# A four-layer graph network on one core: single chunks instead of pairs, a flat compare operand, and a bias added by matmul

## The chip, the cores and the metric

The kernel runs on one core of one Trainium2 chip. The metric is the time of one execution on the device in microseconds, as the median of three runs. The names used below are those of the engines: TensorE (PE in the profile, with its weight loads as PEld), VectorE (DVE), ScalarE (ACT), GpSimd (POOL) and SyncE (SP, whose queue appears as SPq).

## The reference

A graph of 12,500 nodes with 64 features each and 212,500 edges, sorted by their target node `dst`, passes through four residual layers. Ahead of each one the rows are normalized and clipped at zero.

```python
edge_index = jnp.stack([src, dst])
h = jnp.maximum(_layernorm(x, axis=-1), 0.0)
x = x + _L0_gnn_ref(h, edge_index, edge_attr_64, ...)     # messages from an MLP over the edges
h = jnp.maximum(_layernorm(x, axis=-1), 0.0)
x = x + _L1_gnn_ref(h, edge_matrix, ..., src, dst, edge_type_8)   # gated graph unit
h = jnp.maximum(_layernorm(x, axis=-1), 0.0)
x = x + _L2_gnn_ref(h, src, dst, edge_attr_8, ...)        # pair interactions
h = jnp.maximum(_layernorm(x, axis=-1), 0.0)
x = x + _L3_gnn_ref(h, edge_index, ...)                   # two SAGE convolutions

def _sage_conv(x, edge_index, W_l, b, W_r):
    src, dst = (edge_index[0], edge_index[1])
    msgs = x[src]
    agg = jax.ops.segment_sum(msgs, dst, num_segments=x.shape[0])
    cnt = jax.ops.segment_sum(jnp.ones((edge_index.shape[1],), x.dtype), dst, num_segments=x.shape[0])
    mean = agg / jnp.clip(cnt, 1.0)[:, None]
    return mean @ W_l + b + x @ W_r
```

## The kernel before

The edges are padded to 416 chunks of 512. A chunk is four blocks of 128 edges, and since edges are sorted by target, the targets of a chunk lie in a window of 64 nodes. A sum over edges is made on TensorE: for each block one matmul of the gathered rows with a one-hot matrix `sel` (edge by place in the window), whose result VectorE adds to `acc` at the window's place. Rows are gathered by GpSimd, one indirect DMA for each block of 128 edges (`gather`, and `gather_far` in the last layer), so four for each chunk.

The program has five stages, one after the other: edge phase 0 (layer 0), edge phase 1 (layer 1), edge phase 2 (layer 2), and two passes over the convolutions of layer 3 (`s_` = 0 and 1).

**Edge phase 1** runs 52 turns of 8 chunks. Beside the messages of layer 1 it builds the adjacency matrix that layer 3 will use. In each turn from the third on, 48 windows are built. A window is a product of two one-hot matrices: VectorE writes `hot_lo` (128 columns, line 1672) and `hot_hi` (392 columns, line 1674), both by comparing a row of whole numbers in fp16 with one number per partition; TensorE multiplies them (line 2372), and ScalarE moves two windows at a time to `staging` (line 2038). VectorE takes six windows behind each chunk (`build(u)`), so the two compares alternate six times. The operand of the wide compare is `iota_rows[:, :, 0:WIDE]`: seven strips of 56 numbers, each strip padded to 58. The operand of the narrow one is `iota_h`, 128 numbers in one piece. Between the compares `advance()` puts single steps of the gated unit's elementwise work. Other steps of VectorE in a turn are the indices of the next gathers (line 1336), the one-hot `sel` of a chunk (line 1315), the add to `acc` (line 1303) and `see_rows` (line 1685).

**The convolutions** are split by target. The first N0 = 8704 nodes are summed by a dense product with the adjacency matrix, in 17 blocks of 512 nodes (`dense`): for each block 98 matmuls of 128 output columns (line 2571) and 98 of 64 (line 2576, whose two halves of the output partitions alternate). The remaining nodes are summed by chunks, called "far": `gather_far` fetches them, `match_far` builds their `sel_c` (line 1791), `sum_far` multiplies (line 2518) and `add_far` adds to `acc` (line 1805). The first far chunk is C0 = 416 * 8704 // 12500 - MARGIN = 284, so NGC = 132 chunks are far, in turns of RING = 8 from the second turn on. The order on TensorE is written out by hand: `FAR_AT` and `STEPS` say at which of the 98 steps of a block a far sum or a piece of the node work is put. Before the change `sum_far` takes a pair of chunks at once, at steps 5, 29, 53 and 77: the two chunks lie side by side in `gat_c` and `sel_c`, one matmul of 128 by 128 makes the sums of both (the two cross terms beside them are not read), and `add_far` makes one add for each chunk.

Pass 0 also computes the hidden layer and the rows that pass 1 gathers, for 49 groups of 256 nodes: `turn_own`, `conv1` (lines 2475 and 2476), `turn_hid` and `conv2` (line 2493) on TensorE, `hidden` and `rows_q` on VectorE; the list `DONE` says behind which far add VectorE takes them. Dense turns 1 to 16 hold 45 of the groups. Pass 1 makes the output (`turn_sum`, `result`). The bias of the second convolution, `c2_b`, is added before pass 0 to all of `x` in one VectorE instruction (line 1866), from a copy that a DMA spread over the partitions (`b_out`).

GpSimd's far gathers run through a ring of GATS = 8 chunks; the one of chunk n waits until `far_summed` says that chunk n - 8 was summed.

Of the kernel before, what the change touches and what calls it, by code (L numbers as in the profile page):

```python
# [13 lines left out]
P128 = 128  # L14
D = 64
# [29 lines left out]
MARGIN = 5  # L45
# [8 lines left out]
def build_gnn(nc, t, out, n_nodes, chunks, np_nodes):  # L54
# [17 lines left out]
    C0 = CH * N0 // n_nodes - MARGIN  # L72
# [8 lines left out]
    assert NGC % 2 == 0  # L81
# [6 lines left out]
    with ctx:  # L88
# [137 lines left out]
        w_c2 = sb("w_c2", [H, 2 * D])  # L226
        bpart = sb("bpart", [3, H], BF16)
# [43 lines left out]
        ROWS = 7  # L271
        WIDE = CW // ROWS
        assert CW % ROWS == 0 and WIDE % 2 == 0 and IW == CW
        iota_h = spare[:, 0:P128 // 2].bitcast(FP16)
        iota_rows = spare[:, P128 // 2:P128 // 2 + ROWS * (WIDE + 2) // 2].bitcast(FP16).rearrange("p (r c) -> p r c", r=ROWS)
        S0 = P128 // 2 + ROWS * (WIDE + 2) // 2
        SPARE_2 = tT[:, 0, SN:GN]
# [6 lines left out]
        most_rows = SPARE_2[:, 0:SUB]  # L284
        assert S0 + P128 + 96 <= GN
# [23 lines left out]
        gat_c = gat_c.rearrange("p (a k h c) -> p a k h c", a=GATS // 2, k=TL, h=2)  # L309
        sel_c = free_c.rearrange("p (a k h c) -> p a k h c", a=AHEAD // 2, k=TL, h=2)  # L310
# [5 lines left out]

        bias_at = NB * D - D
        assert rel_at + NGC * TL // 2 <= bias_at
        b_out = zone[:, bias_at:bias_at + D]
# [259 lines left out]
        def far_at(s_, u):  # L579
            return bank(2 + far_slot(s_, u, 4) // 2)[:, SN:SN + 2 * W]  # L580
# [24 lines left out]
        def chunk_loop(eng, stages, kind=None, base_lag=0, per=1, nodes=None, side=()):  # L605
# [77 lines left out]
            
# [9 lines left out]
        N_CONSTS = 26  # L693
# [229 lines left out]
        def _(pool):  # L923
# [28 lines left out]
            for tile_, value in ((ones[:, :], 1.0), (ones_b[:, :], 1.0), (eps_c[:, :], EPS),  # L952
# [3 lines left out]
                                 (w_uv[D:D + 1, 0:D], 0.0)):  # L956
# [131 lines left out]
            def gather_far(s_, table):  # L1088

                for k in range(NGC):  # L1090
# [3 lines left out]
                    for n in range(TL):  # L1094
                        nc.gpsimd.indirect_dma_start(  # L1095
                            out=gat_c[:, number % GATS // 2, n, number % 2, :], out_offset=None, in_=table,
                            in_offset=bass.IndirectOffsetOnAxis(ap=src_i[:, (C0 + k) * TL + n:(C0 + k) * TL + n + 1], axis=0),
                        ).then_inc(far_in[number % GATS], 16)
# [10 lines left out]
        def _(dve):  # L1109
# [361 lines left out]
            nc.vector.tensor_copy(iota_h, wide_f[:, 0:P128])  # L1471
            nc.vector.tensor_copy(iota_rows[:, :, 0:WIDE], wide_f.rearrange("p (r c) -> p r c", r=ROWS))
# [131 lines left out]
            def adjacency(p):  # L1604
# [60 lines left out]
                def build(u):  # L1665

                    def hots(it):
                        if u == 0:
                            dve.wait_ge(codes_here, groups0 + it - 1)
                        for w in range(u * SW, (u + 1) * SW):  # L1670
# [3 lines left out]
                            nc.vector.tensor_scalar(hot_hi[w % HOTS][:, 0:CW], iota_rows[:, :, 0:WIDE], codes[:, GW + w:GW + w + 1], None, ALU.is_equal) \  # L1674
# [109 lines left out]
            def match_far(s_, i, u):  # L1784
# [6 lines left out]
                nc.vector.tensor_tensor(sel_c[:, far_slot(s_, u, AHEAD) // 2, :, u % 2, :], at_.unsqueeze(2).to_broadcast([P128, TL, W]),  # L1791
# [3 lines left out]
            def add_far(s_, i, u, base):  # L1795
# [6 lines left out]
                if not isinstance(number, int) or number > 0:  # L1802
                    dve.wait_ge(far_added, number)
                n = u % 2
                nc.vector.tensor_tensor(into, into, far_at(s_, u)[n * D:(n + 1) * D, n * W:(n + 1) * W], ALU.add) \
                    .then_inc(far_added, 1)
# [58 lines left out]
            dve.wait_ge(x_ahead, 32)  # L1865
            order(nc.vector.tensor_tensor(x[:, 0:NBS, :], x[:, 0:NBS, :], b_out.unsqueeze(1).to_broadcast([P128, NBS, D]), ALU.add))
# [9 lines left out]
        def _(act):  # L1876
# [213 lines left out]
            def take_far(s_, i, slot):  # L2090

                act.wait_ge(far_added, min(far_number(s_, i, 0), s_ * NGC + NGC) if isinstance(i, int) else far_number(s_, i, 0))
# [569 lines left out]
```

## Time and profile before

| what | value |
|---|---|
| median of 3 runs | 7510.69 us (7507.32 to 7513.45) |
| the profiled execution's own time | 7507.32 us |
| its span from the first to the last instruction | 7505.8 us |
| mean granted TensorE clock | 0.878 of full speed |
| busy shares of the span: PE, DVE, ACT, POOL | 87%, 67%, 41%, 66% |

In the trace edge phase 1 lies between about 1597 and 3810 us, edge phase 2 up to about 5996 us, pass 0 from there to about 6810 us and pass 1 to the end. A busy share over the whole span mixes these stages; what a change in one of them is worth has to be read from that stage alone. Full speed of TensorE's clock is 2.4 GHz, and the other level that the rows show is half of it.

### The profile page before, as it was taken

The page shows a single profiled execution, that of the slowest core. Times are in us where ns is not written, and L with a number is a line of the kernel's source. Part 1 is how long each engine was busy: PE and PEld are TensorE (multiplying, and loading weights), DVE is VectorE, ACT ScalarE, POOL GpSimd, SP SyncE. Part 2 cuts the span into 40 slices and gives each one's busy share as a digit, 9 for nine tenths or more (in the row PEclk, how much of TensorE's full clock was granted, in tenths as well). Part 3 has the DMA queues.
Part 4 walks back from the last instruction along what each step waited for, and adds up shares of the span by engine and source line. Part 5 has one row for each costly group of instructions (what it writes and reads, how often), then busy time and mean ns, then how long its engine had stood idle before and what let it go on. Part 6 is the DMA issues. An engine that isn't in the chain of part 4 may idle for free.

```text
span 7505.8 us, 162968 instructions
## 1 busy us (share of the span) xinstructions
PE 6560.9 (87%) x33736; PEld 3366.3 (45%) x33897; DVE 5042.8 (67%) x15841; ACT 3099.0 (41%) x5005; POOL 4973.2 (66%) x6116
## 2 busy tenths in 40 slices
PE   6999999966777787877769999999999899998998
PEld 4666666533333333333324444444444345554444
DVE  7777777657888888888756777777777733332222
ACT  5777777634555555555423333333333201110000
POOL 4445454347777777777757777777777467664776
PEclk9999999975666666666679999999999999998999
DMA  4333333332323232323322222222222266665665
GB/s 128 107 105 108 106 107 107 106 124 83 89 84 89 85 89 84 90 86 88 88 48 60 61 61 61 61 60 60 60 61 60 49 181 185 182 180 173 198 192 156
DMA packets 774389, 769.80 MB, mean 103 GB/s; under 512 B 242760, under 2 KB 585861, under 8 KB 774213
## 3 DMA queue, kind: packets, MB, share of 16 engines
q1 hardware_dynamic: 575701, 589.32, 25.4%
q0 software_dynamic: 148032, 161.25, 10.6%
q10 hardware_dynamic: 50544, 17.90, 1.0%
q8 instruction: 50, 0.82, 0.0%
q14 instruction: 62, 0.51, 0.0%
HBM read 581.44 MB, written 187.29 MB: 102 GB/s over the span
## 4 chain that ended last, share of the span: by engine, by line
PE 54%; DVE 11%; issue 11%; POOL 9%; SPq 8%; DVEq 2%; DMA 2%; ACT 2%; another core or an unknown queue 0%; ACTq 0%; POOLq 0%
PE ps L2571 7%; PE ps L2408 6%; PE ps L2216 6%; PE ps L2198 6%; PE ps L2223 5%; POOL zone L1055 5%; SPq L823 4%; PE ps L2576 4%; POOL zone L1095 4%; SPq L816 3%; PE ps L2400 3%; DVE zone L1388 2%; PE ps L2372 2%; PE ps L2214 2%; PE ps L2427 2%
## 5 line engine op out<-in xcount | busy, mean ns | idle before, releaser
L1055 POOL DMA_INDIRECT zone<-tab_msg,idx x1664 | 1639.0, 985 | 526.6 <-issue 453.2
L1055 POOL DMA_INDIRECT zone<-tab_u,idx x1664 | 1587.1, 954 | 601.5 <-issue 492.2
L2038 ACT ACTIVATE zone<-ps 128x792 fp8e4<-128x792 f32 x1200 | 966.5, 829 | 914.0 <-PE ps L2372 889.1
L1388 DVE TENSOR_TENSOR zone<-ps,zone 128x512 f32<-128x512 f32 x1664 | 1064.0, 686 | 370.2 <-PE ps L2400 235.0
L2372 PE MATMUL ps<-zone 128*128 128x396 bf16 x2400 | 930.2, 477 | 292.3 <-DVE zone L1674 153.8
L2198 PE MATMUL ps<-zone 128*128 128x64 f32 (+1 forms) x6656 | 832.2, 282 | 198.3 <-DMA zone<-tab_msg,idx 184.9
L1674 DVE TENSOR_SCALAR zone<-tT,zone 128x392 bf16<-128x392 f16 x2400 | 972.0, 405 | 0.0
L2198 PEld LDWEIGHTS ps<-zone 128*128 128x128 f32 (+1 forms) x6656 | 754.4, 196 | 343.5 <-issue 293.2
L2408 PE MATMUL ps<-zone,w_bas 128*64 128x512 f32 x3328 | 897.7, 618 | 0.0
L2571 PE MATMUL ps<-zone 128*128 128x512 fp8e4 x3332 | 819.4, 382 | 26.0 <-DMA zone<-adj 15.8
L1347 DVE SCALAR_TENSOR_TENSOR zone<-zone,ps 128x512 f32<-128x512 f32 x832 | 566.8, 687 | 269.0 <-ACT zone L1939 167.4
L2064 ACT ACTIVATE zone<-ps 64x512 f32<-64x512 f32 x832 | 491.7, 591 | 504.6 <-PE ps L2393 472.2
L1095 POOL DMA_INDIRECT zone<-tab_h,src_i x528 | 509.4, 965 | 201.8 <-issue 150.1
L1672 DVE TENSOR_SCALAR zone<-tT,zone 128x128 bf16<-128x128 f16 x2400 | 628.9, 262 | 3.6
L1937 ACT ACTIVATE zone<-ps 128x512 f32<-128x512 f32 x832 | 496.8, 597 | 281.5 <-PE ps L2223 227.4
L2372 PEld LDWEIGHTS ps<-zone 128*128 128x128 bf16 x2400 | 237.6, 111 | 834.2 <-ACT zone L2038 326.7
L1095 POOL DMA_INDIRECT zone<-tab_q,src_i x528 | 503.4, 953 | 160.9 <-issue 156.6
L2400 PE MATMUL ps<-zone 128*128 128x512 bf16 x1503 | 492.6, 385 | 127.7 <-DVE zone L1388 122.3
L1939 ACT ACTIVATE zone<-zone 128x512 f32<-128x512 f32 x832 | 524.4, 630 | 26.4
L2216 PE MATMUL ps<-w_l0m,zone 128*128 128x128 f32 x3328 | 481.9, 288 | 0.0
L2571 PEld LDWEIGHTS ps<-zone 128*128 128x128 bf16 x3332 | 306.6, 98 | 387.8 <-issue 110.1
L2223 PE MATMUL ps<-zone 128*128 128x512 f32 x832 | 449.7, 622 | 15.3 <-DVE zone L1325 14.5
(322 smaller groups left out, 8543.5 us busy)
## 6 DMA issues: line engine op xcount, KB each, us to landing
zone<-adj SPq DMA_DIRECT2D x238, 768.0 KB
adj<-zone SPq DMA_DIRECT2D x150, 784.0 KB
zone<-in_dst_row SPq DMA_DIRECT2D x832, 128.0 KB, 2.7
zone<-in_ea_T SPq DMA_DIRECT2D x416, 128.0 KB, 2.6
zone<-src_lin SPq DMA_DIRECT2D x2448, 0.5 KB
zone<-adj SPq DMA_DIRECT2D x34, 896.0 KB
tab_msg<-zone SPq DMA_DIRECT2D x104, 256.0 KB, 2.1
zone<-tab_msg,idx POOLq DMA_INDIRECT x1664
```

Source lines behind the costliest of these rows:

```text
L1055: nc.gpsimd.indirect_dma_start(out=gat(e, u)[:, k, :], out_offset=None, in_=table, in_offset=bass.IndirectOffsetOnAxis(ap=idx[:, u, k:k + ...
L1095: nc.gpsimd.indirect_dma_start(out=gat_c[:, number % GATS // 2, n, number % 2, :], out_offset=None, in_=table, in_offset=bass.IndirectOffs ...
L1388: nc.vector.tensor_tensor(zed[:, b % SL, :], bank(2 + b % 2), inter[:, u % 2, b % 2, :], ALU.mult) \
L1674: nc.vector.tensor_scalar(hot_hi[w % HOTS][:, 0:CW], iota_rows[:, :, 0:WIDE], codes[:, GW + w:GW + w + 1], None, ALU.is_equal) \
L2038: nc.scalar.activation(staging[m][:, :, at_ * 2 * WN:(at_ + 1) * 2 * WN].rearrange("p b (w d) -> p w b d", w=2), pair_[:, :, 0:CX].rearran ...
L2198: last = mm(bank(banks[u % len(banks)])[0:width, 0:W], values(u)[:, k, :], sel(e, u)[:, k, :], start=k == 0, stop=k == TL - 1)
L2216: last = mm(out_[:, k, :], hid1[:, u % 2, k * P128:(k + 1) * P128], w_l0m[:, :], start=False, stop=k == TL - 1)
L2223: mm(bank(u % 2), win[:, u % SL, :], mov[:, u % SL, :], start=True, stop=True).then_inc(mm1_done, 1)
L2372: mm(bank(4 + w % 4)[:, 0:CX], hot_lo[w % HOTS], hot_hi[w % HOTS], start=True, stop=True) \
L2400: mm(bank(2 + b % 2), pair[:, b, :], bas[:, u, :], start=True, stop=True).then_inc(bas_spread, 1)
L2408: mm(bank(4)[(b % 2) * D:(b % 2 + 1) * D, :], w_bas[:, b // 2, :], zed[:, b % SL, :], start=b < 2, stop=b >= NBAS - 2).then_inc(weighed, 1)
L2571: mm(bank(4 + even).rearrange("p (s d) -> p s d", d=SUB), xp(b, 0, 2 * D), a_buf(c)[:, :, b - CUTS[c], :], start=b == 0, stop=b == NBS - 1)
```

## The change

- **Single chunks.** `sum_far` takes one chunk: four matmuls of 64 by 64, alternating between the two halves of the output partitions, at every twelfth step (5, 17, 29, ...). `far_at` alternates between two places instead of the halves of two. `add_far` adds both halves, one behind the other, each waiting for the one before. `DONE` is shifted to fit.
- **One chunk fewer.** `C0` is computed with AHEAD = 4 in the place of MARGIN = 5, so that C0 = 285 and NGC = 131.
- **A flat operand.** The wide compare reads `iota_h[:, 0:CW]`, 392 numbers in one piece.
- **The bias by matmul.** `conv2` adds `b_c2` with a matmul of one partition (a row of ones by the bias row, its first 64 columns zero) on top of each of its two products. The add to all of `x` and its DMA are dropped; one small load and one small memset join those at the start.

```diff
-    C0 = CH * N0 // n_nodes - MARGIN
+    C0 = CH * N0 // n_nodes - AHEAD
...
         def far_at(s_, u):
-            return bank(2 + far_slot(s_, u, 4) // 2)[:, SN:SN + 2 * W]
+            return bank(2 + far_slot(s_, u, 2))[:, SN:SN + W]
...
+            (b_c2[:, D:2 * D], t["c2_b"]),
...
-            nc.vector.tensor_copy(iota_h, wide_f[:, 0:P128])
-            nc.vector.tensor_copy(iota_rows[:, :, 0:WIDE], wide_f.rearrange("p (r c) -> p r c", r=ROWS))
+            nc.vector.tensor_copy(iota_h, wide_f)
...
-                            nc.vector.tensor_scalar(hot_hi[w % HOTS][:, 0:CW], iota_rows[:, :, 0:WIDE], codes[:, GW + w:GW + w + 1], None, ALU.is_equal) \
+                            nc.vector.tensor_scalar(hot_hi[w % HOTS][:, 0:CW], iota_h[:, 0:CW], codes[:, GW + w:GW + w + 1], None, ALU.is_equal) \
...
-                if not isinstance(number, int) or number > 0:
-                    dve.wait_ge(far_added, number)
-                n = u % 2
-                nc.vector.tensor_tensor(into, into, far_at(s_, u)[n * D:(n + 1) * D, n * W:(n + 1) * W], ALU.add) \
-                    .then_inc(far_added, 1)
+                for n in range(2):
+                    if not isinstance(number, int) or 2 * number + n > 0:
+                        dve.wait_ge(far_added, number * 2 + n)
+                    nc.vector.tensor_tensor(into, into, far_at(s_, u)[n * D:(n + 1) * D, :], ALU.add).then_inc(far_added, 1)
...
-            DONE = {0: [(lambda i: hidden(i, 0), 1), (lambda i: rows_q(i, 0), 3), (lambda i: hidden(i, 1), 3), (lambda i: rows_q(i, 1), 5),
+            DONE = {0: [(lambda i: hidden(i, 0), 0), (lambda i: rows_q(i, 0), 2), (lambda i: hidden(i, 1), 3), (lambda i: rows_q(i, 1), 4),
                         (lambda i: hidden(i, 2), 5), (lambda i: rows_q(i, 2), 7)],
-                    1: [(lambda i: result(i, 0), 1), (lambda i: result(i, 1), 1), (lambda i: result(i, 2), 5)]}
+                    1: [(lambda i: result(i, 0), 0), (lambda i: result(i, 1), 1), (lambda i: result(i, 2), 4)]}
...
-            dve.wait_ge(x_ahead, 32)
-            order(nc.vector.tensor_tensor(x[:, 0:NBS, :], x[:, 0:NBS, :], b_out.unsqueeze(1).to_broadcast([P128, NBS, D]), ALU.add))
...
-            act.dma_start(b_out, t["c2_b"].to_broadcast([P128, D])).then_inc(x_ahead, 16)
...
-                    last = mm(bank(1)[:, cols], tT[:, 0, cols], w_c2[:, :], start=True, stop=True)
+                    mm(bank(1)[:, cols], tT[:, 0, cols], w_c2[:, :], start=True, stop=False)
+                    last = mm(bank(1)[:, cols], ones[0:1, :], b_c2[:, :], start=False, stop=True)
...
-                for n in range(2):
-                    pe.wait_ge(far_in[far_slot(s_, u + n, GATS)], far_value(P, s_, i, u + n))
-                    pe.sem_inc(pe_turn, 1)
-                pe.wait_ge(far_matched, number + 2)
+                pe.wait_ge(far_in[far_slot(s_, u, GATS)], far_value(P, s_, i, u))
+                pe.sem_inc(pe_turn, 1)
+                pe.wait_ge(far_matched, number + 1)
...
-                if not isinstance(number, int) or number >= 4:
-                    pe.wait_ge(far_added, number - 2)
+                if not isinstance(number, int) or number >= 2:
+                    pe.wait_ge(far_added, number * 2 - 2)
                     pe.sem_inc(pe_turn, 1)
                 for k in range(TL):
-                    last = mm(far_at(s_, u), gat_c[:, far_slot(s_, u, GATS) // 2, k, :, :].rearrange("p h c -> p (h c)"),
-                              sel_c[:, far_slot(s_, u, AHEAD) // 2, k, :, :].rearrange("p h c -> p (h c)"),
-                              start=k == 0, stop=k == TL - 1)
-                last.then_inc(far_summed, 2)
+                    last = mm(far_at(s_, u)[k % 2 * D:(k % 2 + 1) * D, :], gat_c[:, far_slot(s_, u, GATS), k, :],
+                              sel_c[:, far_slot(s_, u, AHEAD), k, :], start=k < 2, stop=k >= TL - 2)
+                last.then_inc(far_summed, 1)
...
-            FAR_AT = [(2 * v, at_b(5 + 24 * v)) for v in range(RING // 2)]
+            FAR_AT = [at_b(5 + 12 * u) for u in range(RING)]
```

## Rows read from the trace of the kernel before

**Rows 1.** Stretches: length, busy PE, PEld, DVE, ACT, POOL; granted clock, DMA share, GB/s.

```profile
2500.00:3000.00 500.00, 383.40 (x1595) 177.92 (x1596) 423.98 (x1961) 261.55 (x388) 382.13 (x387) 0.62 0.30 87
...
6100.00:6750.00 650.00, 649.22 (x3978) 343.10 (x3977) 208.38 (x651) 68.80 (x179) 457.10 (x480) 1.00 0.65 183
```

**Rows 2.** Groups by line, whole span: busy, mean ns, idle before.

```profile
L1055 POOL DMA_INDIRECT zone<-tab_msg,idx x1664 | 1639.0, 985 | 526.6 <-issue 453.2 <-DVE idx L1336 58.4 <-PE ps L2198 14.9
...
L1674 DVE TENSOR_SCALAR zone<-tT,zone 128x392 bf16<-128x392 f16 x2400 | 972.0, 405 | 0.0
...
L1672 DVE TENSOR_SCALAR zone<-tT,zone 128x128 bf16<-128x128 f16 x2400 | 628.9, 262 | 3.6
```

**Rows 3.** Timeline of edge phase 1 from 3000 us: start, duration, engine, line.

```profile
3000.11 1.45 POOL L1055 DMA_INDIRECT zone<-tab_msg,idx  x1 [0.30 <-issue]
3000.13 0.21 DVE L1685 TENSOR_TENSOR tT<-tT,zone 128x64 f32<-128x64 f32 x1
...
3000.33 0.41 DVE L1315 TENSOR_TENSOR zone<-rel,iota_w 128x256 f32<-128x256 f32 x1
...
3002.26 0.24 DVE L1672 TENSOR_SCALAR zone<-tT,zone 128x128 bf16<-128x128 f16 x1
3002.41 0.41 DVE L1674 TENSOR_SCALAR zone<-tT,zone 128x392 bf16<-128x392 f16 x1
...
3002.74 0.24 DVE L1672 TENSOR_SCALAR zone<-tT,zone 128x128 bf16<-128x128 f16 x1
...
3003.14 0.95 POOL L1055 DMA_INDIRECT zone<-tab_msg,idx  x1 [0.30 <-issue]
```

**Rows 4.** The same view from 1784 us.

```profile
1784.82 1.01 POOL L1055 DMA_INDIRECT zone<-tab_msg,idx  x1 [0.30 <-issue]
...
1785.26 0.23 DVE L1672 TENSOR_SCALAR zone<-tT,zone 128x128 bf16<-128x128 f16 x1
```

**Rows 5.** Chain of waits inside pass 0, 6100 to 6750 us, by line.

```profile
by line: PE ps L2571 48.7%; PE ps L2576 25.7%; PE ps L2518 8.0%; PE ps L2476 5.4%; PE ps L2475 5.4%; PE ps L2493 3.3%; PE ps L2485 1.8%; PE ps L2450 1.7%; issue 0.1%
```

**Rows 6.** Timeline of TensorE in one dense turn of pass 0.

```profile
6142.11 0.49 PE L2475 MATMUL ps<-w_c1l,zone 64*128 64x128 f32 x2
...
6143.68 1.89 PE L2571 MATMUL ps<-zone 128*128 128x512 fp8e4 x8
...
6148.78 1.05 PE L2518 MATMUL ps<-zone 128*128 128x128 f32 x8
6149.67 0.38 PE L2571 MATMUL ps<-zone 128*128 128x512 fp8e4 x1
6149.89 0.61 PE L2493 MATMUL ps<-w_c,tT 128*128 128x128 f32 x4
6150.33 1.46 PE L2571 MATMUL ps<-zone 128*128 128x512 fp8e4 x6
```

**Rows 7.** Timeline of TensorE: one sequence of dense steps in pass 1.

```profile
6904.39 2.76 PE L2571 MATMUL ps<-zone 128*128 128x512 fp8e4 x12
6907.08 1.49 PE L2576 MATMUL ps<-zone 128*64 128x512 fp8e4 x12
6908.50 1.25 PE L2571 MATMUL ps<-zone 128*128 128x512 fp8e4 x5
```

**Rows 8.** Timeline of the start of pass 0.

```profile
6038.61 0.63 PE L2530 MATMUL ps<-zone 128*64 128x64 f32 x8
...
6039.75 6.69 DVE L1866 TENSOR_TENSOR x_nodes<-x_nodes,zone 128x6272 f32<-128x6272 f32 x1
...
6040.59 6.67 POOL L1095 DMA_INDIRECT zone<-tab_h,src_i  x1 [0.30 <-issue]
...
6050.32 2.05 PE L2518 MATMUL ps<-zone 128*128 128x128 f32 x8 [8.67 <-DMA zone<-tab_h,src_i]
```

**Rows 9.** Timeline of the end of pass 1.

```profile
7487.86 0.94 POOL L1095 DMA_INDIRECT zone<-tab_q,src_i  x1 [0.30 <-issue]
7492.85 2.05 PE L2518 MATMUL ps<-zone 128*128 128x128 f32 x8 [11.08 <-DMA zone<-tab_q,src_i]
```

More of the change, by code:

```diff
@@ L44 @@
 AHEAD = 4
-MARGIN = 5
 GATS = 8
@@ L80, in build_gnn @@
     assert PIECES == 3 and GW % HOTS == 0 and WG * GW * WN >= N0
-    assert NGC % 2 == 0
     assert SLOT2_FROM >= 3 and SLOT2_FROM % 2 == 0 and JD % 2 == 1 and DENSE_TURNS == JD - 1 and n_nodes <= SG * SN
@@ L226, in build_gnn @@
         w_c2 = sb("w_c2", [H, 2 * D])
+        b_c2 = sb("b_c2", [1, 2 * D])
         bpart = sb("bpart", [3, H], BF16)
@@ L270, in build_gnn @@
         spare = tT[:, 1, :]
[L271 to L277, printed above, removed]
+        iota_h = spare[:, 0:IW // 2].bitcast(FP16)
+        S0 = IW // 2
         slot_f = spare[0:GW, S0:S0 + P128]
@@ L283, in build_gnn @@
         e0_list = spare[0:1, S0 + P128 + 32:S0 + P128 + 32 + GW].bitcast(I32)
-        most_rows = SPARE_2[:, 0:SUB]
-        assert S0 + P128 + 96 <= GN
+        most_rows = spare[:, S0 + P128 + 96:S0 + P128 + 96 + SUB]
+        assert S0 + P128 + 96 + SUB <= GN
         lo_f, code_f = (hT[0:GW, 0, SN + n * P128:SN + (n + 1) * P128] for n in range(2))
@@ L308, in build_gnn @@
                          ((2 * AW + 2 * TL * D, GATS * TL * D), (free_at[0], AHEAD * TL * W)))
-        gat_c = gat_c.rearrange("p (a k h c) -> p a k h c", a=GATS // 2, k=TL, h=2)
-        sel_c = free_c.rearrange("p (a k h c) -> p a k h c", a=AHEAD // 2, k=TL, h=2)
+        gat_c = gat_c.rearrange("p (s k c) -> p s k c", s=GATS, k=TL)
+        sel_c = free_c.rearrange("p (s k c) -> p s k c", s=AHEAD, k=TL)
         masked = free_c[:, 0:NGC * TL]
@@ L315, in build_gnn @@
         assert free_at[0] + AHEAD * TL * W <= at_zone and 1728 + SB * D <= 1920
-        bias_at = NB * D - D
-        assert rel_at + NGC * TL // 2 <= bias_at
-        b_out = zone[:, bias_at:bias_at + D]
         def xp(b, first, last):
@@ L692, in build_gnn @@
         ALL_LOADED = 16 * (len(LOADS) + 1)
-        N_CONSTS = 26
+        N_CONSTS = 27
         N_LATE = 3
@@ L955, in _ @@
                                  (w_ih[:, 3 * D:4 * D], 0.0), (w_hh[0:D, 2 * D:3 * D], 0.0),
-                                 (w_uv[D:D + 1, 0:D], 0.0)):
+                                 (w_uv[D:D + 1, 0:D], 0.0), (b_c2[:, 0:D], 0.0)):
                 const(nc.gpsimd.memset(tile_, value))
@@ L1095, in gather_far @@
                         nc.gpsimd.indirect_dma_start(
-                            out=gat_c[:, number % GATS // 2, n, number % 2, :], out_offset=None, in_=table,
+                            out=gat_c[:, number % GATS, n, :], out_offset=None, in_=table,
                             in_offset=bass.IndirectOffsetOnAxis(ap=src_i[:, (C0 + k) * TL + n:(C0 + k) * TL + n + 1], axis=0),
@@ L1790, in match_far @@
                 at_ = rel_g[:, k * TL:(k + 1) * TL] if isinstance(k, int) else rel_g[:, bass.ds(k * TL, TL)]
-                nc.vector.tensor_tensor(sel_c[:, far_slot(s_, u, AHEAD) // 2, :, u % 2, :], at_.unsqueeze(2).to_broadcast([P128, TL, W]),
+                nc.vector.tensor_tensor(sel_c[:, far_slot(s_, u, AHEAD)], at_.unsqueeze(2).to_broadcast([P128, TL, W]),
                                         iota_w[:, :].unsqueeze(1).to_broadcast([P128, TL, W]), ALU.is_equal) \
@@ L2090, in take_far @@
             def take_far(s_, i, slot):
-                act.wait_ge(far_added, min(far_number(s_, i, 0), s_ * NGC + NGC) if isinstance(i, int) else far_number(s_, i, 0))
+                act.wait_ge(far_added, min(far_number(s_, i, 0), s_ * NGC + NGC) * 2 if isinstance(i, int)
+                            else far_number(s_, i, 0) * 2)
                 act.sem_inc(act_turn, 1)
@@ L2548, in dense @@
                 for b in range(NBS):
-                    for u, at_ in FAR_AT:
+                    for u, at_ in enumerate(FAR_AT):
                         if at_ == b and u < chunks:
@@ L2589, in turn @@
                         return
-                    for u in range(0, chunks_in(i) if i == JD else 0, 2):
+                    for u in range(chunks_in(i) if i == JD else 0):
                         sum_far(s_, i, u)
```

## The prediction

> **What bounds the kernel now.** I read the busy time by stage first, since the shares of the whole span (TensorE 87%) hide three different limits. In pass 0 TensorE is busy 649 of 650 us at the full clock, but in edge phase 1 only 383 of 500, at a mean clock of 0.62 [rows 1]. The groups by line then tell what edge phase 1 waits for: each of the 1664 gathers takes 0.985 us, and GpSimd's idle time ahead of one is 526.6 / 1664 = 0.316 us, nearly all of it "issue" [rows 2]. So 32 gathers fill 32 x 1.301 = 41.6 us, and a turn lasts just that. An undisturbed gather costs 0.94 + 0.30 = 1.25 us [rows 9], or 40.0 us a turn: edge phase 1 is paced by GpSimd, and it pays 1.6 us a turn for something that lengthens gathers. VectorE, at 424 of 500 us, is close but second.
>
> For pass 0 I read the chain: it is TensorE from end to end, 0.1% "issue" [rows 5]. So whatever is added to TensorE there is paid in full. In pass 1 the end of the chain is a gather: the last one starts at 7487.86 and TensorE sits idle for 11.08 us until its rows land [rows 9]. Pass 1 ends with GpSimd, whose 528 gathers at 1.25 us make 660 us.
>
> **The flat operand.** The wide compare runs 2400 times in edge phase 1 at a mean of 405 ns where a single one shows 0.41 us; the narrow one has a mean of 262 where a single one shows 0.24 [rows 2, 3]. So the narrow one, with a flat operand, is held up now and then; the wide one, over seven strips, is not. And where the narrow one meets a gather at a bad moment the gather pays: one that starts 0.44 us into a gather makes it 1.01 us, while one inside another gather leaves it at 0.95 [rows 3, 4]. I read the flat form as one that shares something with GpSimd. After the change the wide compare has that form too.
>
> What it gives VectorE: its duration falls to somewhere between the narrow compare's 0.24 and its own 0.41. I take 0.30, so 2400 x 0.1 = 240 us of VectorE's time, all of it beside GpSimd's gathers, which set the pace; worth 0 to the end. If that cover were gone, so were this zero; that is the rival below.
>
> What it costs GpSimd: no row shows a wide flat compare. The bounds per gather are 0 (the 0.95 row) and +0.07 (the 1.01 row less 0.94), over some 1600 gathers with windows beside them: 0 to +112 us. Runs of compares (one pair per 0.48 us, [rows 3], 48 pairs a turn) fill 23 of 41.6 us, and only some moments in a gather are bad, so I take +0.02, nearer the lower end: **+33 us**.
>
> **The bias by matmul.** Per group `conv2` now takes 4 records of TensorE from 6149.89 to 6150.33: 0.44 us [rows 6]. It gets 4 more, which alone are another 0.44. But the new matmul has one partition and the product 128, and they alternate. `conv1` shows what alternating shapes cost: 64 and 65 partitions in turn, 8 records of the same 128 columns, 1.57 us from 6142.11 to 6143.68 where 8 x 0.11 would be 0.88 [rows 6]. Four changes of shape cost 0.69. The new `conv2` has four changes as well, so I take 1.57 - 0.44 = 1.13 us per group; the lower bound is 0.44, the upper `conv1`'s price once more for the groups behind the last dense turn, where the clock is lower, some 5 us in all. 49 groups x 1.13 = **+55 us** (22 to 60). Nothing covers it, since pass 0 has no idle time on TensorE [rows 1, 5].
>
> **What it removes.** The add to all of `x` takes VectorE 6.69 us, and the gather beside it takes 6.67 instead of 0.94. TensorE waits 8.67 us for those rows, and its first far sum then runs 2.05 us instead of 1.05, at the lower clock [rows 8, 6]. Without the add, the first chunk has landed and its `sel` is built about 1 us after TensorE gets to step 5. So 8.67 + 1.0 - 1 = **-9 us**. The small load and memset at the start go beside 30 others: 0.
>
> **Single chunks.** A pair costs TensorE 6148.78 to 6149.67 = 0.89 us, 0.445 a chunk [rows 6]. The nearest row to the new form is the small sum of 8 records at 64 by 64: 0.63 to its end, and by its 0.22 of latency about 0.46 of throughput [rows 8]. It stays in one half of the output partitions. The new sum alternates halves, as the 64-column dense steps do: 12 of them take 1.42 us, where 12 full ones take 2.69 (0.224 each), so two run at a time [rows 7]. With 0.224 x 6 = 1.34 the remaining 0.08 and the 0.1 on the way in are the price of changing shape, up to 0.2 in and out. That bounds a chunk by 0.23 + 0.2 = 0.43 (two at a time) and 0.46 + 0.2 = 0.66 (one at a time). I take 0.50, nearer the alternating form. In pass 0: 131 x 0.50 - 66 x 0.89 = **+7 us** (-2 to +28). In pass 1 a turn of TensorE grows by 8 x 0.055 = 0.4 us and stays below GpSimd's 40.0: 98 x 0.224 + 98 x 1.42 / 12 + 4 x 0.89 = 37.1 us now [rows 6, 7]. Worth 0 there.
>
> The second add on VectorE is 131 more instructions a pass, and in pass 0 it is busy 208 of 650 us [rows 1]: 0, while it keeps up. The new waits are met: the far sum at step 29 needs the adds of the chunk at step 5, over 8 us earlier. Only the last chunk of turn 17 is different: its sum waits for adds that are queued on VectorE behind the block sum, five instructions that I estimate at 0.7 us from L1315's 0.41 for half the columns [rows 3], and `turn_own` and `conv1` are queued behind it on TensorE. **+2 us** (0 to 4). The shifted `DONE` puts each piece behind an add that comes just before the step it waits for: 0.
>
> **One chunk fewer.** In pass 1 four gathers less: 4 x 1.25 = **-5 us**. In pass 0 it is in the sum above.
>
> **Sum.** 33 + 55 - 9 + 7 + 2 - 5 = +83 us, on the profiled execution's own 7507.3 (span 7505.8 plus 1.5), which is 3.4 us under the median of the runs. Forecast **7590 us**.
>
> **Rivals.**
> - *The compares hardly touch the gathers.* The 0.95 row with narrow compares inside speaks for it, the 1.01 row against. Then +50 us: 7558.
> - *The bias costs only its records.* The new weights are one row. Against it speaks that `conv1` pays at every change. Then 83 - 33 = +50: 7558; with the one above 7525.
> - *GpSimd is held through whole runs of compares.* Twelve flat compares follow one another without a gap. The gather of 1.45 us has two instructions of VectorE back to back beside it (L1685, then L1315, which ends at 3000.74), and is late by 0.51, just as long as they last [rows 3]. If a run of 6 x (0.48 - 0.10) = 2.3 us held it like that, each of 8 runs in 50 turns would cost over 1 us: +450 us, 8000. Against it: the narrow compares, flat as well, cost next to nothing. The Trainium skill (SBUF — State Buffer, Who interferes with whom) has it that whoever issues first gets the shared pair for the whole instruction and the other fully blocks. No row here has flat compares back to back.
> - *Faster: VectorE paces edge phase 1 after all.* If gathers are late only because VectorE's indices and one-hots come late or in bunches, 240 us less work on it lets GpSimd reach 40.0 us a turn: -1.6 x 52 = -83 us instead of +33, so -33: 7474. It decides from a gain of 65 us in edge phase 1 on. For it: VectorE is busy 85%, and the dearest gathers (1.45 us) lie where its work bunches. Against: 453 of the 527 us of idle time are "issue" [rows 2].
> - *TensorE takes the far sums one at a time*: +21 us on the forecast, 7611, and in pass 1 it then nears GpSimd's 40 us a turn.
>
> **How the numbers follow.** The forecast's case 0.55; compares without effect on gathers 0.17; cheap bias 0.08; far sums one at a time 0.08; runs that hold GpSimd 0.05; faster 0.04; other slips either way 0.03. All but the faster one end over 0.2% slower, and about 0.03 of the slips end within it; 0.2%, 15 us, is about what a measurement of this kernel can tell from no change. So slower 0.93, same 0.03, faster 0.04. The bounds add up to 7507 + (0 + 22 - 9 - 2 + 0 - 5) = 7513 and 7507 + (112 + 60 - 9 + 28 + 4 - 5) = 7697; not all fall to one side, so 7540 to 7660.
>
> **What would show it.** Edge phase 1: the wide compare near 0.30 us with a tail like the narrow one's, VectorE's busy time down by about 60 of 424 us in 500, gathers at a mean of 1.00 to 1.01 instead of 0.985, the phase 33 us longer. Pass 0: `conv2` 1.57 us from start to start, no idle time at its start, the far sum about 0.50, the pass some 55 us longer. Pass 1: 5 us shorter, its end still a gather. I am wrong if gathers in edge phase 1 become shorter, or if `conv2` stays under 1 us.

## The result

The changed kernel takes 7643.4 us (median of 4 runs, 7638.8 to 7652.5) against 7510.9 us of the kernel before on the same chip: a ratio of 1.0178, 95% interval 1.0161 to 1.0196. It is 133 us slower. The forecast was 7590 us, or +83, with a range up to 7660.

The first and the last gather of each stage divide the two traces alike. "Pass 0" runs here from its first gather to the first of pass 1, "pass 1" from there to the end. The two profiled executions have spans of 7505.8 and 7638.6 us, 132.8 us apart.

| us | before | changed | difference | forecast |
|---|---|---|---|---|
| edge phase 1, first to last gather | 2145.0 | 2227.6 | +82.6 | +33 |
| edge phase 2, first to last gather | 2123.4 | 2113.4 | -10.0 | 0 |
| pass 0 | 791.9 | 846.7 | +54.8 | +55 |
| pass 1 | 686.0 | 681.7 | -4.3 | -5 |
| ahead of and between these | 759.5 | 769.2 | +9.7 | 0 |

So the convolution came out as forecast in its sum, and the miss lies where gathers and compares meet. Half of the last row (4.8 us) is the stretch ahead of edge phase 1, which ended anywhere between 1598 and 1604 us in the traces below, whatever their kernel had changed. That the rows of +9.7 and -10.0 cancel is luck: neither was forecast.

### The profile page after: what moved, and what is told of

Read it like the earlier page. It is cut to its first block, busy times and chain, and to the rows that moved or that the text cites. A ratio compares the mean times of both kernels' runs of the same rounds, so it can differ in the third digit from the quotient of the medians.

```text
span 7638.6 us, 166704 instructions
## 1 busy us (share of the span) xinstructions
PE 6650.0 (87%) x35133; PEld 3361.7 (44%) x35133; DVE 4913.9 (64%) x16097; ACT 3097.5 (41%) x5005; POOL 5038.0 (66%) x6109
## 4 chain that ended last, share of the span: by engine, by line
PE 58%; POOL 12%; issue 12%; DVE 9%; DMA 4%; DVEq 2%; ACT 2%; ACTq 0%; POOLq 0%; SPq 0%
POOL zone L1045 9%; PE ps L2394 7%; PE ps L2555 7%; PE ps L2184 7%; PE ps L2202 6%; PE ps L2209 5%; PE ps L2386 4%; PE ps L2560 4%; DMA zone<-tab_msg,idx 3%; POOL zone L1085 3%; PE ps L2358 2%; DVE zone L1378 2%; PE ps L2200 2%; PE ps L2413 2%; PE ps L2404 1%
## 5 line engine op out<-in xcount | busy, mean ns | idle before, releaser
L1045 POOL DMA_INDIRECT zone<-tab_msg,idx x1664 | 1721.4, 1034 | 526.9 <-issue 462.3
L2358 PE MATMUL ps<-zone 128*128 128x396 bf16 x2400 | 905.5, 488 | 234.2 <-ACT zone L2024 146.1
L2555 PE MATMUL ps<-zone 128*128 128x512 fp8e4 x3332 | 844.3, 383 | 24.4 <-DMA zone<-adj 14.0
L1663 DVE TENSOR_SCALAR zone<-tT,zone 128x392 bf16<-128x392 f16 x2400 | 779.3, 325 | 0.0
L2386 PE MATMUL ps<-zone 128*128 128x512 bf16 x1664 | 529.7, 386 | 105.7 <-DVE zone L1378 105.6
L2358 PEld LDWEIGHTS ps<-zone 128*128 128x128 bf16 x2400 | 238.3, 114 | 731.9 <-ACT zone L2024 382.9
L1794 DVE TENSOR_TENSOR acc<-acc,ps 64x64 f32 x524 | 114.4, 218 | 611.3 <-PE ps L2503 528.7
```

The costliest lines, as they stand in the source:

```text
L1045: nc.gpsimd.indirect_dma_start(out=gat(e, u)[:, k, :], out_offset=None, in_=table, in_offset=bass.IndirectOffsetOnAxis(ap=idx[:, u, k:k + ...
L1663: nc.vector.tensor_scalar(hot_hi[w % HOTS][:, 0:CW], iota_h[:, 0:CW], codes[:, GW + w:GW + w + 1], None, ALU.is_equal) \
L2358: mm(bank(4 + w % 4)[:, 0:CX], hot_lo[w % HOTS], hot_hi[w % HOTS], start=True, stop=True) \
L2386: mm(bank(2 + b % 2), pair[:, b, :], bas[:, u, :], start=True, stop=True).then_inc(bas_spread, 1)
L2555: mm(bank(4 + even).rearrange("p (s d) -> p s d", d=SUB), xp(b, 0, 2 * D), a_buf(c)[:, :, b - CUTS[c], :], start=b == 0, stop=b == NBS - 1)
```

## The profile after

First the stretches that answer to [rows 1], with the same columns: one in the middle of edge phase 1, one in pass 0.

```profile
2500.00:3000.00 500.00, 378.57 (x1535) 178.96 (x1534) 369.93 (x1908) 252.35 (x372) 386.25 (x374) 0.59 0.29 84
6200.00:6850.00 650.00, 650.00 (x4292) 318.00 (x4292) 222.96 (x720) 63.71 (x166) 427.49 (x450) 1.00 0.61 171
```

VectorE has 54 us less to do in 500 (369.93 against 423.98), close to the 60 of the forecast, and the phase still takes longer: it issues 374 instructions of GpSimd in the time of 387. In pass 0 TensorE is busy all the time, as before, so what is added to it is paid. Now the groups that answer to [rows 2] (busy, mean ns, idle before):

```profile
L1045 POOL DMA_INDIRECT zone<-tab_msg,idx x1664 | 1721.4, 1034 | 526.9 <-issue 462.3 <-DVE idx L1326 56.6 <-PE ps L2184 7.9
...
L1663 DVE TENSOR_SCALAR zone<-tT,zone 128x392 bf16<-128x392 f16 x2400 | 779.3, 325 | 0.0
```

The wide compare fell from 405 to 325 ns. The gather rose from 985 to 1034, and GpSimd's idle time is what it was (526.9 for 526.6 us): all of the 82.6 us are longer gathers, 1664 x 0.0495 = 82.4. The timeline shows one of the longest (start, duration, engine, line):

```profile
2182.09 0.31 DVE L1663 TENSOR_SCALAR zone<-tT,zone 128x392 bf16<-128x392 f16 x1
2182.19 2.29 POOL L1045 DMA_INDIRECT zone<-tab_msg,idx  x1 [0.30 <-issue]
2182.32 0.24 DVE L1661 TENSOR_SCALAR zone<-tT,zone 128x128 bf16<-128x128 f16 x1
2182.48 0.31 DVE L1663 TENSOR_SCALAR zone<-tT,zone 128x392 bf16<-128x392 f16 x1
...
2183.66 0.31 DVE L1663 TENSOR_SCALAR zone<-tT,zone 128x392 bf16<-128x392 f16 x1
```

The gather is 1.35 us late, and beside it lies a run of flat compares, each of which starts before the last has ended. In [rows 3] compares over strips ran beside a gather of 0.95 us.

One such row proves little, so I sorted all 1664 gathers of the phase by what VectorE has in progress 0.127 us after the gather's start, and took what each is longer than 0.944 us:

```
                          before                  changed
in progress at 0.127 us   gathers  mean  sum      gathers  mean  sum
nothing                     285    0 ns   0 us      515    0 ns   0 us
the narrow compare alone    158    4      1          81    0      0
the wide compare alone      279    1      0         265  239     63
both compares               351    4      2         267  106     28
something else              591  111     66         536  110     59
```

With seven strips a wide compare at that moment cost the gather 1 ns; with a flat operand it costs 239, and 106 where the narrow one is in progress too. The sums of the other three rows hardly move. Of the 150.6 us that gathers are too long in all, 39 gathers of over 1.9 us hold 50; before there was none as long. VectorE pays as well: flat wide compares that start 0.45 to 0.75 us into a gather take 0.38 us on the mean, all others near 0.31, and so the group's mean is 0.325.

In pass 0, from TensorE's timeline, a far sum, `conv2` and the tail, for [rows 6]:

```profile
6245.90 0.45 PE L2503 MATMUL ps<-zone 128*64 128x64 f32 x8
6246.28 1.69 PE L2555 MATMUL ps<-zone 128*128 128x512 fp8e4 x7
```

```profile
6227.35 0.38 PE L2479 MATMUL ps<-w_c,tT 128*128 128x128 f32 x2
6227.67 0.48 PE L2480 MATMUL ps<-b_c,ones 1*128 1x128 f32 x2
...
6228.91 1.47 PE L2555 MATMUL ps<-zone 128*128 128x512 fp8e4 x6
...
6890.65 0.63 PE L2503 MATMUL ps<-zone 128*64 128x64 f32 x16
6896.21 0.69 PE L2503 MATMUL ps<-zone 128*64 128x64 f32 x8 [4.94 <-DVE acc L1794]
```

`conv2` now takes 6228.91 - 6227.35 = 1.56 us where it took 0.44: +1.12. The far sum of one chunk occupies 6246.28 - 6245.90 = 0.38 us. The dense turns with three groups each show what it adds with its changes of shape: from one to the next they grew from 45.1 to 48.6 us, and 3 x 1.12 = 3.36 is the bias, so eight chunks cost 0.1 to 0.2 us more than four pairs. The last row is the tail: the third chunk's sum waits for adds behind the block sum.

## The experiments

All were timed in five rounds against the kernel before. The pieces of the time by trace come first, as in the table above; a row is named by the experiment's label.

| us | ratio, 95% | edge 1 | edge 2 | pass 0 | pass 1 |
|---|---|---|---|---|---|
| before | | 2145.0 | 2123.4 | 791.9 | 686.0 |
| flat_alone | 1.0098 (1.0083 to 1.0114) | 2228.2 | 2114.2 | 792.8 | 686.3 |
| bias_alone | 1.0069 (1.0056 to 1.0083) | 2142.8 | 2123.3 | 843.5 | 688.3 |
| single_alone | 1.0045 (1.0032 to 1.0059) | 2144.8 | 2121.6 | 830.4 | 681.7 |
| after_strips | 1.0094 (1.0078 to 1.0109) | 2145.3 | 2121.9 | 869.8 | 681.8 |
| after_one_more | 1.0178 (1.0164 to 1.0192) | 2242.1 | 2113.9 | 847.1 | 684.7 |
| single_shifted | 1.0000 (0.9991 to 1.0009) | 2147.7 | 2121.2 | 795.5 | 680.3 |
| four_strips | 1.0122 (1.0107 to 1.0138) | 2239.7 | 2123.3 | 792.7 | 686.2 |
| wide_flat | 1.0082 (1.0069 to 1.0096) | 2215.6 | 2123.8 | 792.6 | 687.6 |
| narrow_strips | 0.9987 (0.9978 to 0.9996) | 2137.5 | 2124.4 | 792.8 | 689.3 |
| bias_same_shape | 1.0020 (1.0011 to 1.0029) | 2143.7 | 2122.9 | 809.7 | 687.6 |
| bias_late | 0.9990 (0.9981 to 0.9999) | 2150.8 | 2122.5 | 786.7 | 687.3 |
| both_better | 0.9982 (0.9973 to 0.9991) | 2139.6 | 2122.6 | 786.4 | 686.7 |

Seven of these kernels leave the compares as they were; their edge phase 1 is 2142.8 to 2150.8 us. Kernels with the wide compare flat scatter more: 2227.6 us in the changed kernel and 2242.1 in after_one_more, which adds one small instruction in a later stage. That is how far one execution's figure can be trusted.

**The parts alone.** The wide compare's operand, with all else as before:

```
-nc.vector.tensor_scalar(hot_hi[w % HOTS][:, 0:CW], iota_rows[:, :, 0:WIDE], codes[...], None, ALU.is_equal)
+nc.vector.tensor_scalar(hot_hi[w % HOTS][:, 0:CW], iota_h[:, 0:CW], codes[...], None, ALU.is_equal)
```

> The kernel before with the wide compare's flat operand alone. Theory (the whole miss of the forecast lies here: each gather of edge phase 1 grows by 0.05 us, not 0.02): edge phase 1 is 83 us longer from its first to its last gather, all else as before, 7593 us in all, between 7580 and 7605. Rival (the forecast's +0.02 was right, and the rest of the lost time in edge phase 1 comes from the other parts of the change or from another layout of the memory): 7543 us. Rival (the compare is innocent): 7511 us.

7583.4 us, +73. Edge phase 1 is 83 us longer, as in the changed kernel, so the whole of it is this one operand. I had expected 7593: edge phase 2 is 9 us shorter, as it is in the changed kernel, and I had not asked for that.

The bias by matmul and no add to `x`, with all else as before:

```
-order(nc.vector.tensor_tensor(x[:, 0:NBS, :], x[:, 0:NBS, :], b_out..., ALU.add))
...
-last = mm(bank(1)[:, cols], tT[:, 0, cols], w_c2[:, :], start=True, stop=True)
+mm(bank(1)[:, cols], tT[:, 0, cols], w_c2[:, :], start=True, stop=False)
+last = mm(bank(1)[:, cols], ones[0:1, :], b_c2[:, :], start=False, stop=True)
```

> The kernel before with the bias by matmul alone, and without the add to all of x. Theory (45 groups at 1.12 us at the full clock, 4 at the lower clock at 1.88, 10 us back at the start of pass 0): +48 us, 7559 us, between 7550 and 7568. Rival (the changes of shape cost nothing, only the records do): +22 - 10 = 7523 us.

7561.4 us, +51, all of it in pass 0; the theory's 7559 holds.

The far sums of single chunks, 131 a pass, with the strips and the add to `x` as before:

```
-FAR_AT = [(2 * v, at_b(5 + 24 * v)) for v in range(RING // 2)]
+FAR_AT = [at_b(5 + 12 * u) for u in range(RING)]
...
-C0 = CH * N0 // n_nodes - MARGIN
+C0 = CH * N0 // n_nodes - AHEAD
```

> The kernel before with the far sums of single chunks alone, 131 of them in each pass. Theory (0.46 us a chunk in pass 0 by the gaps between turns, 4 us for the last chunk that waits, 5 us less in pass 1): 7511 us, between 7503 and 7520, not to be told from before. Rival (the sums take turns in TensorE, 0.66 a chunk): 7540 us.

7542.4 us, +32. The time is the rival's 7540, but by chance: a far sum takes TensorE 0.39 us here (6270.49 to 6270.88), as in the changed kernel, and not 0.66. Pass 0 is 38 us longer than before, though in the changed kernel, which has the same far sums and the bias too, it is only 55 longer.

The changed kernel with its strips back:

```
-nc.vector.tensor_scalar(hot_hi[w % HOTS][:, 0:CW], iota_h[:, 0:CW], codes[...], None, ALU.is_equal)
+nc.vector.tensor_scalar(hot_hi[w % HOTS][:, 0:CW], iota_rows[:, :, 0:WIDE], codes[...], None, ALU.is_equal)
```

> The changed kernel with the wide compare put back on seven strips. Theory (the parts add up): 7643 - 83 = 7560 us, and edge phase 1 as in the kernel before, 2145 us from first to last gather. Rival (edge phase 1 is slower for another reason than the operand's form): 7643 us, or anything in between if the parts interact.

7581.6 us in place of 7560. Edge phase 1 is back at 2145.3 us, as expected. But pass 0 is 23 us longer than in the changed kernel, and this edit touches nothing in pass 0. The three parts alone add up to 157 us, the change to 133: nearly the same difference.

**A loop that loads its code.** The trace of single_alone shows where they go, in the timeline of VectorE at one seam of two turns:

```profile
6267.82 0.29 DVE L1767 TENSOR_TENSOR zone<-zone 128x128 bf16<-128x128 f32 x1
...
6271.24 0.69 DVE L1728 COPY zone<-ps 64x512 f32<-64x512 f32 x1 [3.14 <-issue]
...
6275.60 0.69 DVE L1732 TENSOR_TENSOR zone<-zone,ps 64x512 f32<-64x512 f32 x1 [2.95 <-issue]
...
6278.31 0.76 PE L2472 MATMUL ps<-w_c1l,zone 64*128 64x128 f32 x2 [3.58 <-DVE zone L1737]
```

VectorE stands still for 3.14 us where its loop jumps back, and for 2.95 between two adds of the block sum that otherwise follow at 0.03 us. "issue" says that it waited for nothing that the profile shows. `conv1` needs the block sum, so TensorE waits 3.58 us and then runs at the lower clock (granted clock 0.50 from 6278.31 to 6279.90, `conv1`'s first row 0.76 for 0.48 us). This happens at every second turn, five times. The page of the profile has one more witness, the queue that brings instructions (packets, MB, share), in single_alone:

```profile
q14 instruction: 88, 0.72, 0.0%
```

in the changed kernel:

```profile
q14 instruction: 63, 0.52, 0.0%
```

The Trainium skill (Runtime: NRT & Kernel Launch, Instruction fetch mechanics) states that a taken branch whose target is outside the instructions at hand forces a load before execution goes on; the trace agrees, with 3.14 us at the jump. The second stall lies at no jump. Single chunks made the loop longer: the trace has 276 records of VectorE from one jump to the next, two turns, where it had 230. Which place of it is bad I tried to tell in two ways. One instruction more ahead of it, in the changed kernel:

```
+order(nc.vector.memset(flag[:, AT], 0.0))
 rest_of_sums(0, RC)
```

> The changed kernel with one more instruction of VectorE (a memset of one column) ahead of the sums of pass 0, and nothing else. Theory (where VectorE's loop of pass 0 lies among its instructions decides whether code is loaded anew in each round: it starts at instruction 2633 of VectorE in the changed kernel and runs free, at 2634 with the strips put back and at 2635 with single chunks alone, and there it stands still for some 5 us a round, five times): pass 0 gets 23 us longer, 7666 us, and the queue of instructions on the profile page shows about 88 packets instead of 63. Rival (the 23 us come from the operand's form or from another chance): 7643 us and 63 packets.

7650.0 us, 847.1 us in pass 0, 63 packets: no stall. The loop started at 2634, as in after_strips, and ran free. So the number of its first instruction alone does not decide, and my rule is wrong. Against the kernel before on the same chip its ratio is the changed kernel's, 1.0178. Sixteen such lines ahead of the loop in single_alone:

```
+for _ in range(16):
+    order(nc.vector.memset(flag[:, AT], 0.0))
 rest_of_sums(0, RC)
```

> Single chunks alone, with 16 more instructions of VectorE (memsets of one column) ahead of the sums of pass 0, so that its loop starts at instruction 2651. Theory (only a few places of the loop are bad): the stalls go, 7542 - 25 + 2 = 7519 us, 62 packets of instructions. Rival (from 2634 on all places are bad): 7544 us and 88 packets. Rival (the 25 us are not of code loading): 7544 us with the stalls as before.

7511.6 us, a ratio of 1.0000, pass 0 at 795.5 us, 63 packets. Sixteen instructions that do nothing took 31 us away. That the stalls are code being loaded (the packets inside them), and that they depend on where the loop lies, is shown. What makes a place bad is open.

With the stalls gone single chunks cost pass 0 3.6 us, and 3.6 + 51.6 for the bias is 55.2: the 54.8 of the changed kernel, which by luck lies well. I would have called the far sums dear, had I measured them only alone.

**What the operand's form does.** Four strips of 98 in place of seven of 56, with the same gaps:

```
-ROWS = 7
+ROWS = 4
```

> The kernel before with the wide compare over four strips of 98 in place of seven of 56; the operand still has its gaps. Theory (an even count of strips makes VectorE take the shared way, the gaps do not prevent it): as with the flat operand, 0.31 us for the compare alone, gathers of edge phase 1 at 1.03 us, 7583 us. Rival (any operand in strips stays off GpSimd's way): compare at 0.40 us, gathers at 0.985 us, 7510 us.

7605.1 us, more than the 7583 of the theory. The groups of its trace:

```profile
L1055 POOL DMA_INDIRECT zone<-tab_msg,idx x1664 | 1733.6, 1042 | 526.8 <-issue 468.4 <-DVE idx L1336 53.2 <-PE ps L2198 5.2
...
L1674 DVE TENSOR_SCALAR zone<-tT,zone 128x392 bf16<-128x392 f16 x2400 | 768.4, 320 | 0.0
```

320 and 1042 ns: it behaves as the flat one does. Not the gaps keep VectorE away from GpSimd, but the odd seven against 392. This is the rule of the Trainium skill that the prediction cites (VectorE: DVE Perf Modes, What auto-detection actually checks: outermost dimensions even), and the trace agrees. Its edge phase 1 is 11 us longer than that of flat_alone, within the scatter seen above, and its edge phase 2 has not become shorter.

Then the forms exchanged, the wide compare flat, the narrow one over five strips of 26:

```
-nc.vector.tensor_scalar(hot_lo[w % HOTS], iota_h[:, 0:P128], codes[:, w:w + 1], None, ALU.is_equal)
+nc.vector.tensor_scalar(hot_lo[w % HOTS][:, 0:LOW], iota_low[:, :, 0:LOW // LOW_ROWS], codes[:, w:w + 1], None, ALU.is_equal)
```

> The kernel before with the forms of the two compares exchanged: the wide one flat, the narrow one over five strips of 26 (130 columns, of which the last two are not used). Theory (a gather is held through a run of flat compares, since each begins before the one ahead has ended; a compare over strips between two flat ones breaks the run): far less than the 83 us of the flat operand alone, gathers of edge phase 1 at 1.00 to 1.01 us and none that is held for over 0.6 us by compares alone, 7530 to 7550 us. Rival (each flat wide compare costs GpSimd the same, whatever stands beside it): 7575 to 7585 us.

7574.9 us: at the edge of the rival's 7575 to 7585, far from the theory's 7530 to 7550. The theory of runs falls for the most part. No gather is longer than 1.9 us any more, against 39 with 50 us in the changed kernel, so runs do hold a gather; but 110 gathers of 1.4 to 1.9 us now hold 76 us where there were 30 with 20. Sorted as above, the wide compare alone in progress still costs a gather 249 ns. It is the flat wide compare itself that is dear. The 13 of 83 us that are saved are not the price of the runs: the narrow compare left its flat form too, which is worth 31 us of gathers by itself (next experiment), and 13 us are within the scatter.

Both compares over strips:

> The kernel before with the narrow compare over five strips of 26 as well, so that neither compare is flat. Theory (what is left above the undisturbed 0.944 us of a gather is 38 of 68 us by additions with two operands, the rest by narrow compares): gathers of edge phase 1 at 0.97 us, 20 to 25 us less, 7488 us. Rival (the narrow compare costs GpSimd nothing): 7511 us. Rival (VectorE, with more time for each narrow compare, comes late): over 7515 us.

7503.1 us, some 10 us less than before, and not 20 to 25 (edit: that of wide_flat on the narrow compare, the wide one stays on seven strips). The groups show why:

```profile
L1057 POOL DMA_INDIRECT zone<-tab_msg,idx x1664 | 1607.6, 966 | 550.6 <-issue 419.2 <-DVE idx L1338 123.5 <-PE ps L2200 7.9
```

The gathers did fall to 966 ns, 31 us in all, but GpSimd's idle time behind the indices of VectorE rose from 58.4 to 123.5 us [rows 2], with 24 us more of idle time in all. VectorE is now late at times: the two engines are near each other here. These 31 us also correct the table above. It gives the narrow compares 3 us (1 and 2, in the rows where they are in progress at 0.127 us); sorted alike, this trace has 0 there, but the row "something else" fell from 66 to 37 us. So flat narrow compares lengthened gathers that had met another instruction first, and the sort names what stood at one moment, not all that held the gather.

**The bias.** The same matmuls, with a product of the shape of `conv2`'s own:

```
-last = mm(bank(1)[:, cols], ones[0:1, :], b_c2[:, :], start=False, stop=True)
+last = mm(bank(1)[:, cols], ident[:, :], b_c2[:, :], start=False, stop=True)
```

(`b_c2` now has the bias in all 128 rows, with zeros beside it as before.)

> The bias by matmul alone as before, but with a product of the same shape as conv2's own: the identity by 128 rows of the bias, in place of one row of ones by one row of the bias. As many matmuls and columns. Theory (of the 1.12 us a group 0.69 are changes of shape): conv2 takes 0.88 us from start to start, and the whole 7561 - 45 x 0.68 - 4 x 0.9 = 7527 us. Rival (the records are dear by themselves, whatever their shape): 7561 us.

7526.8 us, and TensorE's timeline:

```profile
6240.55 0.39 PE L2489 MATMUL ps<-w_c,tT 128*128 128x128 f32 x2
6240.77 0.39 PE L2490 MATMUL ps<-b_c,ident 128*128 128x128 f32 x2
...
6241.44 1.46 PE L2568 MATMUL ps<-zone 128*128 128x512 fp8e4 x6
```

0.89 us for eight records, where one partition beside 128 takes 1.56. Pass 0 is 33.8 us shorter than in bias_alone, 33.8 / 49 = 0.69 a group: just the 0.69 that the prediction read from `conv1` for four changes of shape. This run alone does not tell a change of shape from a product that is dear for its few partitions. In the kernel before products of 65 partitions and 128 columns in a row follow at 0.11 us (line 2346, four from 1871.44 us on), so 65 partitions are not dear in themselves; for one partition no run has such a row.

The add to `x` moved to the last groups of pass 0, in three parts:

```
-order(nc.vector.tensor_tensor(x[:, 0:NBS, :], x[:, 0:NBS, :], b_out..., ALU.add))
...
+if s_ == 0 and isinstance(i, int) and i == JD and n % 2 == 1:
+    add_bias(n // 2)
```

> The kernel before with its add of the bias to all of x taken from the start of pass 0 and made in three parts between the last groups of pass 0, where no gather runs and VectorE is idle for 5.4 us at a time. Theory (the add held a gather for 6.67 us, and TensorE waited 8.67 us): 10 us less at the start, nothing at the end, 7501 us, between 7497 and 7505. Rival (the add delays the last groups by its 2.2 us each): 7504 to 7508 us. Rival (the start of pass 0 waits for something else anyway): 7511 us.

7506.4 us, 0.9990 (0.9981 to 0.9999): some 5 us instead of 10. The number falls into the first rival's range, but its reason does not hold, as shown below. The first far sum in its trace:

```profile
6055.51 1.26 PE L2524 MATMUL ps<-zone 128*128 128x128 f32 x8 [2.81 <-DMA zone<-tab_h,src_i]
```

It still waits 2.81 us, for a pair needs eight gathers. The changed kernel needs four for its first sum and waits 0.68:

```profile
6124.01 0.65 PE L2503 MATMUL ps<-zone 128*64 128x64 f32 x8 [0.68 <-DVE zone L1780]
```

So the 8.67 us of [rows 8] were two things, the add (bias_late saves 5.9, bias_alone 4.5 with a wait of 4.18) and the pair (2 to 3.5 more). With the add still there the pair's share is less: single_shifted, with single chunks, waits 7.40 us. The adds cost next to nothing where they are now: 2.35 us each inside some 5 of idle time, and the last groups follow at 10.57 us instead of 10.50.

**The two gains together**, narrow_strips and bias_late in one kernel:

> The kernel before with both of the above that may help: the narrow compare over strips, and the bias in three parts between the last groups of pass 0. Theory (the gains add up): 7483 us. Rival: that of narrow compares over strips, 7511 - 5 us.

7497.7 us, 0.9982 (0.9973 to 0.9991), not the 7483 of the theory, which added up what the parts had been expected to give. They gave 10 and 5, together 15. It has the lowest median of all, though its interval overlaps those of its parts, and is 146 us faster than the changed kernel.

## Why the prediction was right and wrong

**The flat operand: mechanism right, size wrong.** The term of +33 us (0.02 us a gather) measured +83 (0.05). It stayed under its upper bound of 112. I sized it by the narrow compare, the only flat one in the trace, and by the share of bad moments. For the narrow one 0.02 us a gather was about right: narrow_strips takes its flat form away and 0.019 goes. But it was no measure of the wide: in progress at 0.127 us it cost a gather 4 ns, the wide one 239. The price is not a small share of a long gather for all, but a quarter of a microsecond for the 16% that meet a wide compare alone and 0.1 for as many that meet both. The rest of the step held: the compare at 0.31 us alone and 0.325 on the mean (I took 0.30), VectorE relieved by 54 us in 500, and nothing gained by it.

**Rivals for that step.** "The compares hardly touch the gathers" and "VectorE paces the phase" are refuted: GpSimd's idle time stayed at 526.9 us. "GpSimd is held through whole runs" happened, as the gather of 2.29 us shows, but 39 times and not some 400, for 50 us in place of 450; and when runs were broken most of the cost came back in shorter pieces. I had set it too high in price and thought of it as all or nothing. What a run costs beyond its single compares stays open. The row it leaned on was read in part only: beside the gather of 1.45 us stand L1336 and L1303 as well, not L1685 and L1315 alone.

**The bias: right in size.** 1.13 us a group were forecast, 1.12 measured, and bias_same_shape shows the split of 0.44 and 0.69. Behind the last dense turn, where the granted clock is 0.50, `conv2` grew by 1.88 us in each of four groups; 45 x 1.12 + 4 x 1.88 = 58, under the upper bound of 60. "Only its records" is refuted.

**What it removes: right for the changed kernel, by a wrong division.** The wait of 8.67 us fell to 0.68, but the add alone accounts for 4.5 to 5.9 of that; the rest came with a first sum of four gathers instead of eight. Bias_late got 5 us where I counted 10 by the same reasoning.

**Single chunks: right where they are, blind to a risk.** 0.50 us a chunk were taken; 0.46 is what the turns show. "One at a time" (0.66) is refuted. The tail, from its first sum to `turn_own`, takes 6.2 us (6890.65 to 6896.84) where it took 1.9: +4.3 instead of 2, just over its bound of 4, since the wait alone is 4.94. "The second add on VectorE is worth 0" held in the changed kernel by luck: the loop grew by 46 records, and in two of five kernels with single chunks code loads then cost 23 and 31 us (after_strips against the changed kernel in pass 0, single_alone against single_shifted in all). No case of the forecast had this.

**One chunk fewer: right**, -4.3 for -5.

**Not foreseen:** edge phase 2 is 10 us shorter. So it is in flat_alone and after_one_more, but not in four_strips or wide_flat. Shorter gathers are not the reason: they take 950 ns in place of 954 in the changed kernel and in flat_alone, but 953 in after_one_more, with the same 10 us. The three kernels that have it share the layout of memory that comes with dropping the strips altogether (the work areas behind the operands start at column 196 of their buffer, in every other kernel at 264 or later). No step of the change works in that phase, and no run tells the layout from another cause: it stays open.

## What to carry to other kernels

A faster form of an instruction on one engine can be the slower kernel, if it takes a way that it shares with the engine that sets the pace; look first at who paces the stage and what lies beside it, and size the cost by the instruction in question, not by a shorter one of the same form. A change that makes a loop body longer should be timed with the loop moved by some instructions as well, and the count of instruction packets on the page of the profile tells whether a difference is of that kind. A small matmul of another shape between equal ones can cost more by its changes of shape (0.69 us here) than by its columns (0.44): give it the shape of its neighbours.

## What the runs showed that I had not expected

- Code loads of VectorE inside a loop of 276 records: 3.14 and 2.95 us a round, 25 more packets on the queue of instructions, 31 us in all, gone with 16 empty instructions ahead of it.
- Sensitivity early in a gather: with nothing of VectorE in progress 0.127 us after their start gathers took 0.944 us to within 18 ns (800 of them in two traces), whatever ran later beside them. Sorted at 0.06 or 0.15 us it is the same, at 0.20 single ones reach 1.02, so the moment is known no closer.
- An operand of four strips with gaps takes the shared way as a flat one does (320 ns for the compare, 1042 for the gather); one of seven does not (405 and 985).
